# A binary convolution block: who adds the input back for the last five images

### What is the reference?

```python
def _L0_conv_ref(x, w1, gamma1, beta1, mean1, var1, w2, gamma2, beta2, mean2, var2):
    ...
    out = _pad(x)
    out = _conv(bsign(out), bsign(w1))
    out = jax.nn.relu(_bn(out, gamma1, beta1, mean1, var1))
    out = _pad(out)
    out = _conv(bsign(out), bsign(w2))
    out = _bn(out, gamma2, beta2, mean2, var2) + x
    return jax.nn.relu(out)
...
x = x + _L0_conv_ref(_gn(x), L0_conv_w1, ...)
```

### What does the change do?

Images 27 and 28 are added by accumulating DMAs, 29 by GpSimd alone in four quarters, 30 and 31 by VectorE in halves, all four behind its last residual. VectorE's additions that stood between its last residuals are gone. From step 32 on GpSimd's additions no longer wait for the second convolution's differences. Images 27 and 28 are stored whole, 29 to 31 in halves, in the order 27, 29, first half of 30, 28, second half of 30, 31.

```diff
-    TAIL = 5
+    TAIL = 3
...
         def by_dma(i):
 
-            return i % 2 == 1 and i < B - TAIL
-
-        def added(i):
-
-            return sum(0 if by_dma(n) else ADDS // HALVES if n >= B - TAIL else ADDS for n in range(i + 1))
+            return i < B - TAIL and (i % 2 == 1 or i == B - 4)
+
+        def on_vector(i):
+
+            return i >= B - 2
+
+        def added(i, h=HALVES - 1):
+
+            return ADDS * sum(not by_dma(n) for n in range(i)) + (h + 1) * ADDS // HALVES
...
             def store_half(i, h):
-                n = i - (B - TAIL)
-                if h == 0 and i < B - 1:
-                    sp.wait_ge(out_ready, added(i))
+                if on_vector(i):
+                    sp.wait_ge(tail_out, HALVES * (i - (B - 2)) + h + 1)
                 else:
-                    sp.wait_ge(tail_out, n + (h if i == B - 1 else 0) + 1)
+                    sp.wait_ge(out_ready, added(i, h))
                 sp.dma_start(out_dram[i][:, half(h)], xs[:, i, half(h)]).then_inc(stored, 16)
 
-            for i in range(B - TAIL, B):
-                for h in (1, 0) if i == B - 2 else (0, 1):
-                    store_half(i, h)
+            for i in range(B - 4):
+                store(i)
+            store_half(B - 3, 0)
+            store_half(B - 3, 1)
+            store_half(B - 2, 0)
+            store(B - 4)
+            store_half(B - 2, 1)
+            store_half(B - 1, 0)
+            store_half(B - 1, 1)
...
                         ins.then_inc(tail_u, 1)
-                        if h == 0:
-                            finish(i - 1)
                     return
...
             def finish(i):
 
-                for h in range(0 if i == B - 1 else 1, HALVES):
+                for h in range(HALVES):
...
-                if t == B + 2:
-                    finish(B - 3)
                 residual(t - 3)
...
-                if B - TAIL <= t - 4 < B - 3:
-                    finish(t - 4)
-                if t == B + 3:
+                if t == END - 1:
+                    finish(B - 2)
                     finish(B - 1)
...
             def add_input(i, h0, h1, diffs_done):
 
-                if not 0 <= i < B - 1 or by_dma(i):
-                    return
-                if i >= B - TAIL:
-                    h1 = min(h1, ADDS // HALVES)
-                else:
+                if not has(i) or by_dma(i) or on_vector(i):
+                    return
+                if diffs_done < B:
                     pool.wait_ge(diffs_ready[1], diffs_done)
...
                 add_by_dma(t - 5)
-                if t % 2 == 0:
-                    add_input(t - 6, 2, ADDS, min(t, B))
-                add_input(t - 5, 0, 2, min(t, B))
+                if t - 5 == B - 3:
+                    add_input(B - 3, 0, ADDS, B)
+                else:
+                    if t % 2 == 0:
+                        add_input(t - 6, 2, ADDS, min(t, B))
+                    if t % 2 == 1:
+                        add_input(t - 5, 0, 2, min(t, B))
```

More of the change, by code:

```diff
@@ L179, in by_dma @@
         def by_dma(i):
-            return i % 2 == 1 and i < B - TAIL
-        def added(i):
-            return sum(0 if by_dma(n) else ADDS // HALVES if n >= B - TAIL else ADDS for n in range(i + 1))
+            return i < B - TAIL and (i % 2 == 1 or i == B - 4)
[3 more added lines that the diff above has]
+            return ADDS * sum(not by_dma(n) for n in range(i)) + (h + 1) * ADDS // HALVES
         def wait_added(eng, i):
             if by_dma(i):
-                eng.wait_ge(x_added[i % RING], 16 * (i // RING + 1))
+                eng.wait_ge(x_added[i % RING], 16 * sum(by_dma(n) for n in range(i % RING, i + 1, RING)))
             else:
@@ L233, in _, with store @@
                 sp.dma_start(xs[:, i, :], x_dram[i]).then_inc(x_loaded[i % BATCH], 16)
-            for i in range(B - TAIL):
+            def store(i):
                 wait_added(sp, i)
```

### Where does the old version spend its time?

How to read it: one execution, slowest core, us unless ns; L and a number is a source line. 1 busy time by engine, 2 the same in 40 slices (tenths; PEclk the granted TensorE clock), 3 DMA queues, 4 the chain that set the end, 5 groups by cost and what they waited for, 6 DMA issues and landing times.

```text
span 153.9 us, 2336 instructions
## 1 busy us (share of the span) xinstructions
PE 140.5 (91%) x625; PEld 60.4 (39%) x625; DVE 137.5 (89%) x288; ACT 133.2 (87%) x152; POOL 96.8 (63%) x193
## 2 busy tenths in 40 slices
PE   6779999999999999999999999999999999999300
PEld 2224444344444444444444444444444344444100
DVE  2999899999999999999899989999998788877980
ACT  3259757999999999999999999999999999979720
POOL 1776424264598658764778277945876488833990
PEclk9999999999999999999999999999999999999985
DMA  5999999999999999998393919394657729563677
GB/s 160 363 413 416 410 411 407 374 343 333 330 370 294 416 317 348 312 302 303 72 317 77 291 69 268 141 219 192 134 229 171 290 53 300 143 192 136 259 284 275
DMA packets 12396, 41.31 MB, mean 268 GB/s; under 512 B 1504, under 2 KB 1504, under 8 KB 12384
## 3 DMA queue, kind: packets, MB, share of 16 engines
q1 hardware_dynamic: 10368, 34.35, 57.2%
q0 software_dynamic: 1872, 6.82, 23.1%
q10 hardware_dynamic: 144, 0.00, 0.1%
HBM read 17.57 MB, written 16.78 MB: 223 GB/s over the span
## 4 chain that ended last, share of the span: by engine, by line
PE 72%; POOL 8%; DVE 8%; ACT 4%; issue 2%; DMA 2%; POOLq 1%; ACTq 0%; DVEq 0%
PE acc L759 41%; PE acc L741 21%; PE acc L720 10%; POOL xs L664 5%; DVE bn L355 4%; ACT planes L296 2%; DMA xs<-x 2%; DVE u L423 2%; DVE diffs L400 1%; ACT u L323 1%; POOLq L62 1%; ACT planes L281 1%; POOL th L598 0%; DVE stat L364 0%; POOL planes L589 0%
## 5 line engine op out<-in xcount | busy, mean ns | idle before, releaser
L759 PE MATMUL acc<-diffs,w_sign 128*128 128x512 bf16 x324 | 80.0, 383 | 0.1
L664 POOL TENSOR_TENSOR xs<-xs,u 128x256 f32<-128x256 f32 x64 | 48.0, 783 | 26.9 <-DVE diffs L400 15.7
L759 PEld LDWEIGHTS acc<-diffs,w_sign 128*128 128x128 bf16 x324 | 31.0, 97 | 41.4 <-issue 3.9
L400 DVE TENSOR_TENSOR diffs<-planes 128x1088 bf16<-128x1088 bf16 x54 | 38.9, 720 | 6.4 <-ACT planes L296 6.4
L741 PE MATMUL acc<-planes,w_sum 128*128 128x512 bf16 x162 | 44.5, 384 | 0.0
L423 DVE SCALAR_TENSOR_TENSOR u<-acc,y_scale,xs 128x512 f32<-128x512 f32 x62 | 43.4, 742 | 0.3
L355 DVE BATCH_NORM_STATS2 bn<-xs 128x6 f32<-128x512 f32 x64 | 41.8, 664 | 1.5 <-DMA xs<-x 1.5
L281 ACT ACTIVATE planes<-xs,neg_mean 128x1024 bf16<-128x1024 f32 x32 | 36.9, 1152 | 6.1 <-POOL neg_mean L585 5.8
L323 ACT ACTIVATE u<-u,z_bias,rstd 128x1024 f32<-128x1024 f32 x31 | 38.4, 1240 | 0.8 <-DVE u L423 0.8
L296 ACT ACTIVATE planes<-acc,th_bias 128x1024 bf16<-128x1024 f32 x32 | 35.5, 1109 | 1.8 <-PE acc L720 1.5
L309 ACT COPY acc<-acc 128x512 f32<-128x512 f32 x50 | 29.4, 589 | 4.0 <-PE acc L741 3.9
(11 more groups left out here) (61 smaller groups left out, 44.6 us busy)
## 6 DMA issues: line engine op xcount, KB each, us to landing
xs<-x SPq DMA_DIRECT2D x31, 512.0 KB, 6.1
out<-xs SPq DMA_DIRECT2D x27, 512.0 KB, 3.1
xs<-u POOLq DMA_DIRECT2D x13, 512.0 KB, 5.3
out<-xs SPq DMA_DIRECT2D x10, 256.0 KB, 2.3
w_raw<-w SPq DMA_DIRECT2D x2, 384.0 KB, 6.1
xs<-x SPq DMA_DIRECT2D x2, 256.0 KB, 2.8
prm_sb<-prm ACTq DMA_DIRECT2D x1, 4.0 KB, 2.9
```

Of the source, the lines that this page charges most:

```text
L400: nc.vector.tensor_tensor(diffs[l][:, q].rearrange("p e r c -> p e (r c)"), even, odd, ALU.subtract).then_inc(diffs_ready[l], 1)
L664: nc.gpsimd.tensor_tensor(xi, xi, u[:, i % RING, half(h, ADDS)], ALU.add).then_inc(out_ready, 1)
L759: ins = nc.tensor.matmul(sums[:, e, :], w_sign[:, l, e * KW + k, :], diffs[l][:, q, e, :, k:k + W], start=False, stop=(k == KW - 1), skip_ ...
```

### How fast was the old version?

| what | us |
|---|---|
| median of three runs | 156.11 |
| lowest and highest | 155.77, 157.27 |
| profiled execution, time | 155.71 |
| its span | 153.9 |
| TensorE busy in it | 140.5 (91%) |
| VectorE busy | 137.5 (89%) |
| ScalarE busy | 133.2 (87%) |
| GpSimd busy | 96.8 (63%) |
| DMA queue of loads and stores, share of 16 engines | 57.2% |
| DMA queue of GpSimd (the accumulating DMAs), share | 23.1% |

### Did it help?

The edit cost 1.6% of the run time.

| kernel | median us (lowest to highest) | ratio to before, 95% interval |
|---|---|---|
| before | 157.14 (155.77 to 157.32, 5 runs) | |
| changed | 159.89 (158.88 to 160.31, 5 runs) | 1.0165 [1.013, 1.0199] |

The account below looks back on a forecast made before the run. The prediction took DMA work as the new bound: 140.3 + 2 x 2.73 + 6 x 1.34 = 153.8, span 154.6, 0.7 us later, cut to 0.3 for overlap. It predicted no change: 156.4 us, range 155.0 to 158.0.

Parts of the forecast that it names:

- ready about 143.5: Tail, GpSimd: image 29, the only image left to GpSimd there, would be ready for its additions about 143.5 us.
- four additions of 0.92: Tail, GpSimd: image 29 alone would take four additions of 0.92 us each.
- near 147.2: Tail, GpSimd: its additions of image 29 would end near 147.2 us; before, its run of ten ended at 150.10.
- Without a gap: Tail, DMA: from 140.3 us two additions of 2.73 and six images of stores of 1.34 follow without a gap, to 153.8.
- the prediction's sum: Tail, DMA: 140.3 + 2 x 2.73 + 6 x 1.34 = 153.8 us for the traffic's end, making a span of 154.6.
- The discount for overlap: Tail, DMA: additions and stores may overlap a little, so 0.3 us later was taken instead of 0.7.
- VectorE's last addition: Tail, VectorE: four half-image additions without a break behind the last residual, the last near 148.9, about 1.2 us before the old end.
- the engines' early end: Tail, GpSimd and VectorE: they finish earlier, near 147.2 and 148.9 us, but the gain is spent on the DMA queues.
- The slow case: Tail, DMA: image 28's addition, issued at 141.7, lands after 11.0 us, holding image 28 and three half images; time 159.8 us.
- the 0.85 at the end: End of the span: the old traffic stopped about 153.05 us, 0.85 before the end.
- 2.73 us by the shares before: DMA: an addition of one image occupies all 16 engines for 0.231 x 153.9 / 13 = 2.73 us.

### Why was the prediction wrong?

The prediction said no change, 156.4 us (155.0 to 158.0); the changed kernel took 159.89 us. About 1.0 us of the miss is the kernel before itself, which took 157.14 us in five runs where three had shown 156.11. The rest is in the tail, from the end of the last matmul to the end of the span: 10.02 us before, 12.75 us after. The last matmul of the changed kernel's profile ends 1.67 us later, mainly for slower loads at the start, so its times minus 1.67 are times on the axis of before.

**The main cause.** 1.6 of the 2.7 us are an idle stretch of the DMA engines. GpSimd, held up by VectorE, finished image 29 at 151.77 us, and the store of its second half stood second in the ordered store queue, ahead of images 28, 30 and 31, which were ready by 150.75; the DMA engines stood idle from 150.9 to 152.6 and then had 4.7 us of stores to do, where before only three half images were left behind GpSimd's end. It takes both, the late addition and its place in the queue: with that store alone moved to the end, GpSimd still as late, the tail was 11.14 us; with VectorE alone made to wait until GpSimd was done, it was 11.12 us. The remaining 1.1 us are the work of the added DMA additions (images 27 and 28): the three remedies (the late store last, VectorE behind GpSimd, GpSimd's old wait for the last row differences put back) gave 11.14, 11.12 and 11.13 us, and all at once 11.09, but with GpSimd's old wait put back and the DMA addition of image 28 left out the tail was 9.41 us. That addition left out alone changed nothing (12.73 us), since the gap only grew.

**The step that failed: image 29 "ready about 143.5", "four additions of 0.92", done "near 147.2".** On the time axis of before it was done at 150.10. Two things were missed, and both are GpSimd and VectorE in each other's way.
- Ready 1.4 us late (the ReLU ends at 146.56, 144.89 on the time axis of before). The change drops GpSimd's wait for the last row differences; its two additions of image 26 then run from 141.61 to 143.31, and the differences that VectorE starts at 141.74 take 2.16 us instead of 0.73. VectorE's residual of image 29 and ScalarE's ReLU of it follow late. With the wait alone put back, the differences took 0.73 us and the tail was 11.13 us.
- Not four additions of 0.92 but 5.12 us. The 0.92 was an average of rows in which VectorE's additions stood apart, with residuals between them; the prediction counted the unbroken run of VectorE as a gain for VectorE alone. The third addition of GpSimd took 3.06 us, VectorE's whole run of 2.48 us and its own time; with VectorE made to wait behind them, the four took 2.77 us.

The Trainium skill, page "SBUF — State Buffer", section "Who interferes with whom", states that a VectorE instruction with two SBUF inputs contends with a GpSimd instruction that reads SBUF, and that whoever comes second is blocked until the first has finished. Both stretches here agree that one side blocks the other (2.16 us against 0.73, and 3.06 us against about 0.7), and both operations of VectorE have two inputs in SBUF. They differ in how long: the side that was held waited not for one instruction but for two of GpSimd's, and for all four of VectorE's. Had this rule been set beside the change, the dropped wait and the unbroken run would have been the two places to look at.

**"Without a gap" failed with it.** The prediction let two DMA additions and six images of stores follow one another without a gap. The size of that work was about right: 14.8 us from the issue of image 27's addition to the last byte. With all three remedies in, that addition was issued at 140.47 and the last traffic ended about 155.18: 14.7 us. The prediction put the issue at the end of the ReLU, but GpSimd issues it 0.3 us after that, which is most of the difference between the tail of 11.1 us and the 10.7 us that the prediction's sum implies. What was wrong was to read such a sum as the end, rather than as the earliest end: each store must also be at the head of its queue when the engines come free.

**The discount for overlap failed.** The prediction took 0.4 us off because additions and stores might overlap. In the changed kernel the DMA share is 1.02 from 144 to 151 us, with additions and stores together, and the gap-free tail is no shorter than the sum. The Trainium skill, page "DMA: Bandwidth & Descriptors", section "Issuing engines are not separate DMA queues", says that DMAs started by different engines run on the same 16 DMA engines; these shares agree.

**What held, and what was luck.** VectorE's last addition was put near 148.9 and came at 148.84 on the time axis of before. That is partly luck: VectorE's row differences were held for 1.43 us, and its four additions then took 2.48 us, where they took 3.10 with GpSimd's old wait put back. That the engines' early end would be spent behind the DMA queues did not happen in the changed kernel, where GpSimd ended no earlier; it held once the waits were out: with all three remedies in, GpSimd and VectorE were done 5.03 us after the last matmul, against 6.22 before, and the tail was still 11.09 us. The slow case that the prediction named, image 28 landing 11.0 us after issue, was not what happened: it landed after 7.1 us, before GpSimd was done. That its 159.8 us lies beside the measured 159.89 is chance; the terms it names (141.7 + 11.0 + 2.5 stores of 1.34 + the 0.85 at the end) make a span of 156.9 and a time of 159.1 us.

### What carries over to other kernels?

When additions are dealt out anew between GpSimd and VectorE, cost them for the new neighbours: an average from rows where the two alternated says nothing for a run where one of them doesn't pause, and a wait that looks needless may be what keeps them apart. In an ordered store queue, put the piece whose end is least certain last, and count the bytes from it on (here 1.8 MB instead of 0.8). When several unlike remedies end at the same time, look for the next limit below, here the DMA work, and test it with the first one already removed.

### What did the runs show of the hardware?

- GpSimd got no turn in a run of four VectorE additions: one addition of GpSimd, begun in the same instant as the run, took 3.06 us. With GpSimd's old wait put back, it was let in after one: GpSimd's fourth addition took 1.17 us, and VectorE's second 1.21 us instead of 0.68. What decides between the two was not tried and stays open.
- The other way round it is the same: VectorE's row differences waited through two GpSimd additions in a row and took 2.16 us instead of 0.73.
- A DMA addition of one image takes about twice the DMA engines' time of a store of one, by estimates from these rows: 2.73 us by the shares before, and 2.66 us by what its removal gave back (1.72 us of tail and 0.94 us of new idle time), against 1.34 us. While one runs alone, the DMA share is 1.03 at 197 GB/s; while stores run alone, 1.01 at 386 GB/s.
